# Order of ScalarE's and VectorE's work in a fused attention and quantized feed-forward kernel

**Profile.** How to read it: one execution, slowest core, us unless ns; L and a number is a source line. 1 busy time by engine, 2 the same in 40 slices (tenths; PEclk the granted TensorE clock), 3 DMA queues, 4 the chain that set the end, 5 groups by cost and what they waited for, 6 DMA issues and landing times.

```text
span 1446.8 us, 21115 instructions; the slowest of 8 cores (1435.7 to 1446.8 us)
## 1 busy us (share of the span) xinstructions
PE 1252.4 (87%) x6658; PEld 602.1 (42%) x6658; DVE 713.6 (49%) x1348; ACT 600.6 (42%) x1011; POOL 180.2 (12%) x162
## 2 busy tenths in 40 slices
PE   0379998889788889999899999999989999999995
PEld 0134443434334344444444444444444444444442
DVE  1898876423333346777666633444333334333440
ACT  2446654124444442222333334444554444444442
POOL 1545500041100011111101110000000000000000
PEclk9999999999999999999999999999999999999997
DMA  9434554255657666666555553211111111111101
GB/s 281 142 110 146 158 183 148 83 187 149 177 184 214 196 202 182 182 176 167 165 176 164 181 184 126 90 44 37 51 52 37 37 37 37 37 37 37 37 30 44
DMA packets 66684, 177.61 MB, mean 123 GB/s; under 512 B 7440, under 2 KB 23824, under 8 KB 66448
## 3 DMA queue, kind: packets, MB, share of 16 engines
q1 hardware_dynamic: 54384, 132.74, 30.6%
q0 software_dynamic: 12192, 43.52, 9.1%
HBM read 142.68 MB, written 33.55 MB: 122 GB/s over the span
## 4 chain that ended last, share of the span: by engine, by line
PE 54%; DMA 8%; ACT 6%; DVE 6%; issue 5%; DVEq 0%; ACTq 0%; SPq 0%; POOL 0%; POOLq 0%
PE pb L608 24%; PE pb L638 22%; DMA stg<-w_c 7%; PE pb L659 4%; PE pb L623 3%; ACT pr L855 2%; DVE stg L770 1%; ACT pr L872 1%; ACT ob L865 1%; DVE stg L765 1%; PE pb L650 1%; DMA w1q_sp<-stg 1%; DVE fb L704 1%; ACT ptb L883 1%; DVE fb L723 1%
## 5 line engine op out<-in xcount | busy, mean ns | idle before, releaser
L638 PE MATMUL pb<-big,ptb 128*128 128x512 bf16 (+1 forms) x2048 | 495.2, 388 | 51.5 <-ACT ptb L883 38.0
L608 PE MATMUL pb<-big,tin 128*128 128x512 bf16 (+1 forms) x2048 | 502.3, 390 | 1.2 <-PEq L166 1.2
L608 PEld LDWEIGHTS pb<-big,tin 128*128 128x128 bf16 x2048 | 205.4, 101 | 253.6 <-issue 33.4
L638 PEld LDWEIGHTS pb<-big,ptb 128*128 128x128 bf16 x2048 | 193.0, 99 | 251.7 <-issue 69.8
L723 DVE SCALAR_TENSOR_TENSOR fb<-pb,st,stg 128x512 f32<-128x512 f32 x128 | 96.1, 751 | 276.4 <-PE pb L608 272.5
L881 ACT COPY ptb<-pb 128x512 bf16<-128x512 bf16 x128 | 74.2, 581 | 296.3 <-PE pb L623 296.3
L883 ACT ACTIVATE ptb<-pb,st 128x512 bf16<-128x512 f16 x128 | 87.2, 682 | 246.3 <-PE pb L623 246.3
L704 DVE TENSOR_SCALAR_CACHE_REDUCE fb<-pb 128x512 f32<-128x512 f32 x128 | 88.2, 689 | 151.9 <-PE pb L608 133.3
L248 PE MATMUL pb<-xnT,wk 128*128 128x512 bf16 x512 | 122.5, 390 | 2.0 <-ACT xnT L397 2.0
L732 DVE TENSOR_REDUCE mx<-fb 128x1 f32<-128x512 f32 x128 | 86.9, 679 | 38.1 <-ACT fb L888 38.1
L855 ACT ACTIVATE pr<-fb,st 128x512 bf16<-128x512 f32 x128 | 90.6, 710 | 36.2 <-DVE st L712 36.2
(11 more groups left out here) (80 smaller groups left out, 998.9 us busy)
## 6 DMA issues: line engine op xcount, KB each, us to landing
stg<-w_c SPq DMA_DIRECT2D x128, 512.0 KB, 5.0
x<-x_keys SPq DMA_DIRECT2D x32, 512.0 KB, 4.6
tab<-rope_c SPq DMA_DIRECT2D x32, 256.0 KB, 5.0
xr<-x_keys POOLq DMA_DIRECT2D x16, 512.0 KB, 5.9
partial<-xr POOLq DMA_DIRECT2D x16, 512.0 KB, 3.6
xr<-partial POOLq DMA_DIRECT2D x16, 512.0 KB, 4.9
out<-xr POOLq DMA_DIRECT2D x16, 512.0 KB, 3.0
big<-wk_c SPq DMA_DIRECT2D x8, 512.0 KB, 17.0
```

Of the source, the lines that this page charges most:

```text
L608: mm = e.matmul(FB[k % 2][:], tin[t % 2][:, j * 128:(j + 1) * 128], (big0[:, c * 4096 + j * 512:c * 4096 + (j + 1) * 512] if t < 16 else w ...
L638: mm = e.matmul(OB[h][:], ptb[k % 2][:, s * 128:(s + 1) * 128], (big1[:, c * 4096 + s * 1024 + h * 512:c * 4096 + s * 1024 + (h + 1) * 512 ...
```

**Starting point.**

| what | before |
|---|---|
| time, three runs | median 1458.45 us (1452.05 to 1465.0) |
| the profiled execution's own time | 1448.34 us |
| its span on the slowest core | 1446.8 us |
| TensorE matmul busy | 1252.4 us (87%) |
| VectorE busy | 713.6 us (49%) |
| ScalarE busy | 600.6 us (42%) |
| mean granted TensorE clock, slowest core | 0.961 |
| chain that ended last, TensorE's share | 54% |

**Task.**

```python
xn = _layernorm(x, axis=-1)
# attention, S = 4096, H = 1024
q = xn @ Wq.T + bq;  k = xn @ Wk.T + bk;  v = xn @ Wv.T + bv
q = q * t + rotate_every_two(q) * t;  k = k * t + rotate_every_two(k) * t
probs = softmax(einsum('bsh,bth->bst', q, k) / sqrt(512))
attn = einsum('bst,bth->bsh', probs, v)
# feed-forward, hidden 4096
def act_quant(x):
    scale = 127.0 / clip(max(abs(x), axis=-1), EPS, None)
    return clip(round(x * scale), -128.0, 127.0), scale
def weight_quant(w):
    scale = 1.0 / clip(mean(abs(w)), EPS, None)
    return clip(round(w * scale), -1.0, 1.0), scale
def qlinear(x, w, b):
    xq, sx = act_quant(x);  wq, sw = weight_quant(w)
    return einsum('bsd,hd->bsh', xq, wq) / (sx * sw) + b
h = gelu(qlinear(layernorm(xn, gamma, beta), w1, b1))
x = x + attn + qlinear(h, w2, b2)
```

**Change tried.** VectorE: the row maximum of tile i + 1 (and the hidden tile's last maximum and scale) is placed ahead of the weight work of chunk 7 of step i; before, it stood behind it. The sum of the exponentials moves from chunk 2 to chunk 5. ScalarE: four of the eight chunks of a tile are exponentiated or quantized ahead of the tile's first eviction of transposes, and one more after each of the first four evictions; before, all eight stood ahead. The attention output of the tile before is still evicted after four exponentials; that of tile 15 now comes after two quantizations of tile 16.

```diff
@@ VectorE, loop over chunks c of step i @@
-                                if 0 <= i <= 15:
-                                    softmax_sum(i)
                             if i + 1 < 16:
                                 score_evict(i + 1, c)
...
+                            if c == 5 and 0 <= i <= 15:
+                                softmax_sum(i)
+                            if c == 7:
+                                if i + 1 < 16:
+                                    row_max(i + 1)
+                                elif i + 1 < 32:
+                                    hidden_max(i + 1, 7)
+                                    hidden_scale(i + 1)
                             for k in abs_chunks(i, c):
                                 if k % 2:
                                     abs_sum(k)
                             k = quant_chunk(i, c)
                             if k is not None:
                                 quantize(k)
-                        if i + 1 < 16:
-                            row_max(i + 1)
-                        elif i + 1 < 32:
-                            hidden_max(i + 1, 7)
-                            hidden_scale(i + 1)
@@ ScalarE @@
                     for i in range(32):
-                        if i < 16:
-                            for c in range(4):
-                                exp(i, c)
-                            if i:
-                                out_evict(i - 1)
-                            for c in range(4, 8):
-                                exp(i, c)
-                        else:
-                            if i == 16:
-                                out_evict(15)
-                            for c in range(8):
-                                quant(i, c)
+                        make = exp if i < 16 else quant
+                        make(i, 0)
+                        make(i, 1)
+                        if i == 16:
+                            out_evict(15)
+                        make(i, 2)
+                        make(i, 3)
+                        if 1 <= i < 16:
+                            out_evict(i - 1)
                         for c in range(8):
                             evict(i, c)
+                            if c < 4:
+                                make(i, c + 4)
                             if 16 <= i + 1 < 32:
                                 gelu(i + 1, c)
                             for k in abs_chunks(i, c):
```

**Forecast.** The prediction took TensorE to bound the kernel wherever it doesn't wait, once in each fused-stage step. Its terms, 59 + 25 + 4 = 88 us off 1458, gave 1372 us, range 1352 to 1396.

**Outcome.** The kernel now needs 5.9% less time.

The changed kernel takes 0.9414 of the time of the kernel before, with a 95% interval of 0.9337 to 0.9491: 1371.5 us by that ratio, for 1456.9 us. In a second batch it took 1357.0 us for 1453.4 us, a ratio of 0.9332 (0.9286 to 0.9378). In three of the first batch's six executions the cores of one die ran at a granted clock of 0.82 to 0.86 and took 1482.6 to 1548.0 us; the ratio leaves them out, and as the profiled execution (1505.26 us) is one of them, its trace is read here on core 5 of the other die, whose span is 1365.0 us.

What follows compares the result with a forecast made beforehand.

Steps and rivals of the forecast that it cites:

- Feed-forward half: Feed-forward steps of the fused stage: wait on first evicted transposes (38.0 us) and fifteen slow products (1.4 us each) go, 59 us.
- Attention steps that quantize weights: Eight attention steps: row maximum placed first comes 2.4 us earlier, some 0.5 us of wait remains; 19 us, with clock about 25.
- Weight sums: Five attention steps summing the weights' magnitudes: transfers set most of the pace, so only 4 us gained.
- Changes of function: One step interleaving exponentials with the first gelus: may cost a few microseconds, not priced.
- The strongest way to slower: Feed-forward steps: late quantizations hold hidden-buffer chunks, adding a mid-step stall of 4 us each; about 1520 us; chance of slower 0.02.

**Why the prediction was right.**

The forecast was 88 us off 1458, given as 1372 us (the sum makes 1370). Measured were 1371.5 us in the first batch, 85.4 us off, and 1357.0 us in the second, 96.4 us off. Main cause of the outcome: TensorE no longer stands so long, once in a step, behind work that was queued ahead of what it needs: in most steps that quantize weights and in those of the feed-forward half it stood 2.4 to 3.6 us before, and 1.1 us or less after. By parts, four quantizations ahead of the first eviction alone took the kernel from 1451.1 to 1393.7 us, and the row maximum ahead of the weight work alone to 1413.3 us; both gains together, 6.65% by ratios, make that of the whole change, 6.68%.

**Feed-forward half, forecast 59 us: right, its price of the clock by luck.** The argument was that the wait for the first evicted transposes goes (38.0 us in 15 waits), and with it a slow product behind each, 1.4 us. The half became 55.9 us shorter. Of that, 36.4 us is the wait (38.0 to 1.6); the other 19.5 us is nearly all the clock (TensorE's busy time fell by 20.0 us), where the forecast said fifteen times 1.4, or 21. The twelve steps between 941.9 and 1339.1 us of the trace before show that the clock doesn't fall behind every such wait. Two of these steps, as stretches, and the products behind three waits of one length, from the timeline:

```profile
1074.79:1106.75 31.96, 29.58 (x162) 14.35 (x161) 12.89 (x23) 15.59 (x25) 1.60 (x4) 1.00 0.13 42
1106.75:1140.66 33.91, 31.25 (x162) 14.74 (x161) 12.87 (x23) 15.57 (x25) 1.59 (x3) 0.95 0.12 39
```

```profile
983.29 3.26 PE L638 MATMUL pb<-big,ptb 128*128 128x512 fp8e4 x8 [2.38 <-ACT ptb L883]
...
1050.57 2.30 PE L638 MATMUL pb<-big,ptb 128*128 128x512 fp8e4 x8 [2.38 <-ACT ptb L883]
...
1084.21 1.89 PE L638 MATMUL pb<-big,ptb 128*128 128x512 fp8e4 x8 [2.38 <-ACT ptb L883]
```

Four of the twelve took 31.95 us, a step without a wait (29.4 us) and 2.5 us of waiting; eight took 33.6 to 33.9 us, 1.7 us more than those four, which is what the slow products cost where they come. These 1.7 us fall on two products in changing shares: 3.26 and 2.25 us from 983.29 on, 2.30 and 3.21 from 1050.57 on, where two undisturbed ones take 1.89 each. The forecast took its 1.4 us from one product, the first of such a pair, and charged it to all fifteen steps, of which eleven were slow. A price too low and steps too many nearly cancel, which is luck; the mechanism was as argued.

**Attention steps that quantize weights, forecast about 25 us: right in the wait, not in the clock.** The argument was that the row maximum, and with it the exponentials and the output's transposes, come 2.4 us earlier, and that some 0.5 us of the wait remains. The remaining wait was 0.54 us in a step of the change's first trace (first batch, core 5) and 0.80 to 1.11 us in its second (second batch, core 1). The nine steps became 20.5 us shorter in the first trace, at a granted clock of 0.94, 28.6 us in the second, at 0.99, and 32.7 us with the row maximum moved alone, also at 0.99. TensorE's idle time in them fell by 22.1, 15.2 and 18.8 us, around the 19 forecast for the wait. Its busy time rose by 1.6 us in the first trace and fell by 13.4 and 14.0 us in the others, where the forecast had 6 for the clock and gave no working for it. So that 25 lies between the outcomes is luck in this term: where the clock stays near full it is worth 13 to 14 us, and in the first trace a clock of 0.81 in parts of each step (last section) took it back.

**Weight sums, forecast 4 us: right in the mean.** From one core to another they became 3.0 us shorter in the first trace and 2.9 us (200.7 to 197.8) in the second, but the eight cores of the trace before lie 12 us apart in this stretch (192.1 to 204.0), so one core shows nothing. The mean of the eight is 198.0 us before, 193.7 in the second trace, 193.6 with the row maximum alone and 199.1 with the quantizations alone. That transfers set the pace there was not tested.

**Changes of function, left unpriced: no cost.** In the one step where exponentials meet the first gelus, ScalarE loads its tables seven times, from 856.05 us on; the eighth load of these groups, at 299.06 us, is that of the kernel's first exponential. Groups of instructions in the trace after, core 5 (line, engine, operation, count: busy us, mean ns; idle time before):

```profile
L856 ACT ACT_TABLE_LOAD x4 | 5.1, 1283 | 32.5 <-DVE st L712 32.4
L889 ACT ACT_TABLE_LOAD x4 | 5.1, 1283 | 0.1
```

The kernel before has one load at each of the two places. ScalarE's busy time in that step rises from 17.0 to 24.8 us, and the step takes 34.0 us in both, as TensorE sets it. The Trainium skill's page "ScalarE: Activation LUTs", section "What ACT_TABLE_LOAD costs", states about 1283 ns for a load and about 1380 ns of draining with it. The trace agrees with the first; of the second it shows nothing: in this step an exponential starts at 862.04 us behind a load from 860.74 to 862.02.

**The strongest way to slower, 1520 us by a second stall in each feed-forward step: did not come.** The late quantizations fit beside the products: a feed-forward step of the first trace takes 29.42 us and TensorE is busy for all of it.

```profile
1093.21:1122.63 29.42, 29.42 (x162) 14.32 (x161) 12.88 (x23) 15.45 (x25) 1.60 (x4) 1.00 0.14 46
```

**Interleaving the exponentials in attention brings nothing that can be measured.** With all eight put back ahead, and the rest of the change kept, the kernel took 1359.2 us, a ratio of 0.9362 with an interval that overlaps the change's own. The attention output's product of 3.6 us stands between the first transposes and the product that needs them, so TensorE has no use for an earlier eviction there; in neither kernel does it wait for one in steps 6 to 14. In the weight-sum steps it does, 11.8 us with all eight ahead and 11.3 us with the change, so interleaving doesn't remove those waits either.

**What to carry to other kernels.**

In a queue that is worked off in order, ask of each item who waits for it: a batch of eight equal items put ahead of the one thing that TensorE needs next cost 2.5 us a step, and putting four of them behind it cost nothing, since they had the rest of the step for it. A small reduction that starts a chain goes ahead of bulk work on its engine. Price a wait of TensorE by the step's length against a step without a wait, not by the wait's own length: here 2.5 us of waiting cost 4.2 us in eight steps of twelve.

**What was not expected of the hardware.**

The clock's answer to the same wait differs. Of the fifteen feed-forward waits in the trace before, thirteen were 2.38 us long, at the same place of their steps. Behind four of them the product ran at full clock, 2.4 GHz (1.89 us, step at 1.00); behind nine it took 2.30 to 3.28 us. So no length of the wait divides them. Where the product took 3.29 us, behind the one wait of 2.66 us, the granted clock of that stretch is 0.55, the lower level of 1.2 GHz and a little more. With six quantizations ahead of the first eviction in place of four, fourteen waits of 0.96 to 1.18 us were all followed by a product of 1.89 us. What decides between the two answers to 2.38 us stays open.

There is also a lower clock that no long wait precedes. Four stretches of the first trace of the change, core 5, three around the output's transposes at 640.78 us and one later in the same step:

```profile
638.30:640.78 2.48, 1.94 (x9) 0.70 (x8) 0.68 (x2) 2.23 (x6) 0.00 (x0) 0.99 0.80 193
640.78:641.50 0.72, 0.71 (x12) 0.72 (x13) 0.42 (x2) 0.00 (x0) 0.00 (x0) 0.81 0.84 302
641.50:643.60 2.10, 2.10 (x12) 0.93 (x10) 1.78 (x3) 1.30 (x3) 0.00 (x0) 0.81 0.09 31
...
657.00:664.00 7.00, 7.00 (x36) 3.27 (x35) 5.37 (x7) 1.04 (x2) 2.62 (x1) 0.87 0.87 231
```

The granted clock falls from 0.99 to 0.81, between the two levels, behind a wait of only 0.54 us. In the change's second trace TensorE waited 0.80 to 1.11 us at the same place, longer, and the transposes behind took 0.61 us, the full-clock time, where they take 0.69 here. And in the last stretch the clock is 0.87 where TensorE has been busy without a pause since 641.50 us. So it is not the wait that brings this one. The Trainium skill's page "TensorE: Matmul & The Clock Gate", section "Seeing it yourself", tells of a current limit of a whole die with a clock of 13/16, or 0.812, beside the two levels. The 0.81 of these stretches agrees with that level. The page tells of it as held while the load lasts, and this the trace doesn't bear out: the clock is 1.00 again from 645.0 us on, with TensorE as busy. No run here shows what brought it, and it stays open why one execution has it and another doesn't.
